# Reordering the start-up and the turn between two batches in a one-core transformer block

**Profiler page.** The page is one execution under the profiler, slowest core; times in us unless marked ns, Lnnn a source line. Parts: engine busy times, 40 slices in busy tenths (PEclk is TensorE's granted clock), DMA queues, the critical chain, the costliest instruction groups (busy, mean ns, idle before and its releaser), DMA issues.

```text
span 1740.5 us, 25932 instructions
## 1 busy us (share of the span) xinstructions
PE 1683.4 (97%) x8577; PEld 1431.1 (82%) x8577; DVE 1051.9 (60%) x1801; ACT 669.6 (38%) x1333; POOL 772.6 (44%) x562
## 2 busy tenths in 40 slices
PE   6899999999999998999999999998899999999998
PEld 4678888888888887888888888886567888888886
DVE  6466676767766767667676776766663333333335
ACT  5554444544444444454454444446421111111111
POOL 2465555754556554565565555737430220220200
PEclk8999999999999999999999999998999999999999
DMA  7654455435444756444544454446100010000002
GB/s 278 212 123 115 116 126 127 119 97 142 113 125 109 216 138 189 126 113 108 140 108 116 121 125 124 109 106 203 50 37 1 37 37 0 36 36 0 0 0 96
DMA packets 82226, 181.71 MB, mean 104 GB/s; under 512 B 18897, under 2 KB 18921, under 8 KB 81406
## 3 DMA queue, kind: packets, MB, share of 16 engines
q1 hardware_dynamic: 82174, 181.04, 38.1%
HBM read 69.81 MB, written 10.50 MB: 46 GB/s over the span
## 4 chain that ended last, share of the span: by engine, by line
PE 89%; DVE 4%; DMA 2%; ACT 2%; SPq 1%; issue 1%; POOL 0%; DVEq 0%; ACTq 0%
PE ps_x L1473 20%; PE ps_x L1475 20%; PE ps_x L1474 20%; PE ps_s L1545 11%; PE ps_s L1473 6%; PE ps_s L1475 6%; PE ps_s L1474 6%; SPq L396 1%; DVE st L991 1%; DMA wmod_a<-w_mod 1%; DVE acc L1108 1%; DMA rows_scratch<-gate_T 0%; DMA wo_raw<-w_attn 0%; DMA pT_lo<-turned 0%; PE ps_s L1508 0%
## 5 line engine op out<-in xcount | busy, mean ns | idle before, releaser
L601 POOL TENSOR_TENSOR pT_lo<-pT_lo,pT_hi 128x512 fp32r<-128x512 f32 (+2 forms) x320 | 368.1, 1188 | 305.8 <-ACT pT_hi L760 305.8
L754 ACT ACTIVATE probs<-ps_s,nmax 128x1024 f32<-128x1024 f32 (+7 forms) x256 | 189.7, 741 | 351.1 <-DVE nmax L1084 347.1
L1094 DVE STREAM_TRANSPOSE turned<-probs 128x1024 f32<-128x1024 f32 (+7 forms) x256 | 191.3, 762 | 21.6 <-ACT probs L754 20.8
L1473 PE MATMUL ps_x<-hT_hi,wqk_hi 128*128 128x512 f32 x512 | 200.3, 391 | 1.2 <-DVE acc L1108 1.2
L1475 PE MATMUL ps_x<-hT_hi,wqk_lo 128*128 128x512 f32 x512 | 199.4, 389 | 0.0
L1474 PE MATMUL ps_x<-hT_lo,wqk_hi 128*128 128x512 f32 x512 | 199.3, 389 | 0.0
L1084 DVE TENSOR_REDUCE nmax<-ps_s 128x1 f32<-128x1024 f32 (+7 forms) x256 | 194.0, 758 | 8.7
L1108 DVE SCALAR_TENSOR_TENSOR acc<-ps_x,rinv,acc 128x512 f32<-128x512 f32 x256 | 177.4, 735 | 0.4 <-PE ps_x L1475 0.4
L760 ACT ACTIVATE pT_hi<-pT_lo 128x512 fp32r<-128x512 f32 (+2 forms) x320 | 159.6, 577 | 42.8 <-DMA pT_lo<-turned 42.6
L1296 DVE SCALAR_TENSOR_TENSOR hid<-ps_s,bgu,hid 128x512 f32<-128x512 f32 x48 | 36.0, 751 | 223.2 <-PE ps_s L1475 223.2
L563 POOL TENSOR_TENSOR w_gd_hi<-wf_land,ones 128x2048 fp32r<-128x2048 f32 x7 | 25.2, 3603 | 306.8 <-PE ps_x L1475 306.4
(11 more groups left out here) (180 smaller groups left out, 3999.0 us busy)
## 6 DMA issues: line engine op xcount, KB each, us to landing
pT_lo<-turned SPq DMA_DIRECT2D x512, 128.0 KB, 2.4
pT_lo<-turned SPq DMA_DIRECT2D x512, 64.0 KB, 2.0
wqk_raw<-w_attn SPq DMA_DIRECT2D x32, 512.0 KB, 3.7
wf_land<-w_routed SPq DMA_DIRECT2D x6, 1538.0 KB
wv_raw<-w_attn SPq DMA_DIRECT2D x16, 512.0 KB, 4.5
wo_raw<-w_attn SPq DMA_DIRECT2D x32, 256.0 KB, 3.2
wmod_b<-w_mod SPq DMA_DIRECT2D x4, 1024.0 KB, 9.6
acc<-x_in SPq DMA_DIRECT2D x4, 1024.0 KB, 8.3
```

Of the source, the lines that this page charges most:

```text
L601: nc.gpsimd.tensor_tensor(p_part(pT_lo, g, part), p_part(pT_lo, g, part).bitcast(F32), p_part(pT_hi, g, part).bitcast(F32), ALU.subtract). ...
L754: nc_act.activation(probs_tile(i).rearrange("p (a n) -> p a n", n=n), score_tile(i), ACT.Exp, bias=nmax[:, i:i + 1], accum_out=rsum[:, par ...
L1094: v.transpose(turned[g][:, :, 0:i + 1, i % TPG, :].rearrange("p c j i -> p j c i"), probs_tile(i).rearrange("p (j c k) -> p j c k", c=4, k ...
L1473: mm(out, stat[0], mov[0], start=first, stop=False)
```

**Old kernel.**

| what | value |
|---|---|
| median of 3 runs | 1749.11 us (1748.72 to 1749.36) |
| the profiled execution | 1742.31 us, span 1740.5 us |
| mean granted TensorE clock | 0.986 of full |
| TensorE (PE) busy | 1683.4 us, 97% |
| VectorE (DVE) busy | 1051.9 us, 60% |
| ScalarE (ACT) busy | 669.6 us, 38% |
| GpSimd (POOL) busy | 772.6 us, 44% |

**Reference program.**

```python
mod = (silu(c) @ wmod).reshape(2, 6, 1, -1)
sa, ca, ga, sb, cb, gb = (mod[:, i] for i in range(6))
ga = (2 * (ga >= 0) - 1) * maximum(abs(ga), 0.25)        # gb alike
h = layernorm(x) * (1 + ca) + sa
k, q, v = (einsum('ihd,bpd->biph', W, h) for W in (W_K, W_Q, W_V))   # 16 heads of 128
attn = softmax(causal_masked(q @ k.T) / sqrt(128))
x = x + ga * einsum('df,bqf->bqd', W_O, flat(attn @ v))
h = layernorm(x) * (1 + cb) + sb
x = x + gb * (shared_experts(h) + routed_experts(h))
```

**Patch.** It has three parts. At the start the load of the second group of rows is issued ahead of the first head's weights; the statistics of three of its tiles are taken before the modulation columns are copied, whose matmuls run after one transposed chunk and not after three; the fourth group's statistics come earlier and its apply is done by GpSimd. The gate rows and the first head's output weights are sent before the second batch's rows are stored, and `scale_wo(0, 0)` with its split comes at the end of the first unit. In slot H a third order of banks (CHANGE) is used, output tiles stand between the value projections, and the finished rows are stored, measured and replaced two tiles at a time; the last pair is measured in slot H + 1. The rest of the diff passes the new order through (`par % 2`, `par != 1`) and counts semaphores anew.

```diff
-            "q0 z1 z0 o4 o5 o6 Q1 K1 K0 o7 o0 o1 o2 o3")]
+            "q0 z1 z0 o4 o5 o6 Q1 K1 K0 o7 o0 o1 o2 o3",
+            "q0 z1 v0 z0 o4 o5 v1 o6 v2 o7 v3 o0 Q1 o1 K1 K0 o2 o3")]
+        CHANGE = 2
+        PAIRS = [4, 6, 0, 2]
...
 # SyncE
             load_mod(1, wmod_a[:, 1])
+            sp.dma_start(x_sb[:, 1], tiles(x_in, 1)).then_inc(x_loaded[1], 16)
             load_head(wqk_raw[:, :, :, :].rearrange("p k c n -> p (k c n)"), 0, 0, wqk_loaded, 2)
-            sp.dma_start(x_sb[:, 1], tiles(x_in, 1)).then_inc(x_loaded[1], 16)
...
-            store_h1(0)
             sp.wait_ge(bank_emptied, GATES + 1)
             sp.dma_start(rows_dram.rearrange("v b (c p) -> (v b c) p", p=P), gate_T[:, :]).then_inc(rows_stored, 16)
-            store_h1(1)
             sp.wait_ge(rows_stored, 16)
             sp.dma_start(ga_row[:, :], rows_dram[0, 0:1, :].to_broadcast([P, D])).then_inc(ga_loaded, 16)
             load_head(wo_raw[:, :], 0, 3, wo_loaded)
+            store_h1(0)
+            store_h1(1)
...
-            slot(H, 2, 0, (H // 2 + 1, 2), between=gate_b1)
-            sp.wait_ge(bank_emptied, first_of(H, 0) + PLACE[0]["o7"] + 1)
-            sp.dma_start(tiles(x2_dram, 1), acc[:, TPG:QT, :]).then_inc(x2_stored[1], 16)
-            sp.wait_ge(bank_emptied, first_of(H, 0) + PLACE[0]["o3"] + 1)
-            sp.dma_start(tiles(x2_dram, 0), acc[:, 0:TPG, :]).then_inc(x2_stored[0], 16)
+            def store_x2(k):
+                t = PAIRS[k]
+                sp.wait_ge(bank_emptied, first_of(H, CHANGE) + PLACE[CHANGE][f"o{t + 1}"] + 1)
+                sp.dma_start(x2_dram[0, t * P:(t + 2) * P, :].rearrange("(t p) d -> p t d", p=P), acc[:, t:t + 2, :]) \
+                  .then_inc(x2_stored[k], 16)
+            def load_x_b1(k):
+                t = PAIRS[k]
+                sp.wait_ge(x2_stored[k], 16)
+                sp.wait_ge(ln_stat, TPG * TG + 2 * k + 2)
+                sp.dma_start(acc[:, t:t + 2, :], x_in[1, t * P:(t + 2) * P, :].rearrange("(t p) d -> p t d", p=P)) \
+                  .then_inc(x_b1_loaded[k], 16)
+            load_wo(H, 0)
+            load_wv(H // 2 + 1, 2)
+            gate_b1()
+            move_probs(H, 1)
+            store_x2(0)
+            move_probs(H, 0, before_last=lambda: sp.wait_ge(wqk_split, H + 2))
+            load_qk(H + 2, 2, waited=True)
+            store_x2(1)
+            load_x_b1(0)
+            store_x2(2)
+            load_x_b1(1)
             load_wo(H + 1, 1)
-            for k in range(2):
-                sp.wait_ge(x2_stored[1 - k], 16)
-                sp.wait_ge(ln_stat, TPG * (TG + k + 1))
-                sp.dma_start(acc[:, TPG * (1 - k):TPG * (2 - k), :], tiles(x_in, NG + 1 - k)).then_inc(x_b1_loaded[1 - k], 16)
-            slot(H + 1, 3)
+            store_x2(3)
+            load_x_b1(2)
+            move_probs(H + 1, 1)
+            load_x_b1(3)
+            move_probs(H + 1, 0, before_last=lambda: sp.wait_ge(wqk_split, H + 3))
+            load_qk(H + 3, 3, waited=True)
...
 # GpSimd
+            pool.wait_ge(ln_shift, TG)
+            for t in range(TPG):
+                nc.gpsimd.tensor_scalar(x_b1[:, 1, t], x_b1[:, 1, t], rstd[:, TG - 1, t:t + 1], shift[:, TG - 1, t:t + 1],
+                                        ALU.mult, ALU.add).then_inc(x3_ready, 1)
...
-            split_wo(0, None)
             split_wv(1, V_3 + 1)
+            split_wo(0, None)
...
 # ScalarE
             layer_norm_apply(2, x_b1[:, 0], x_b1[:, 0])
-            layer_norm_sd(3)
             start_proj(FIRST_Q1, Q1)
+            layer_norm_sd(3)
...
-            layer_norm_apply(3, x_b1[:, 1], x_b1[:, 1])
...
 # VectorE, slot
+                def finished(k):
+                    t = PAIRS[k]
+                    dve.wait_ge(bank_emptied, at + PLACE[par][f"o{t + 1}"] + 1)
+                    tile_stats(TG + k // 2, acc[:, t - t % TPG:t - t % TPG + TPG], (t % TPG, t % TPG + 1))
...
+                if par == CHANGE:
+                    out(6)
+                    values(2)
+                    T(1)
+                    T(0)
+                    out(7)
+                    values(3)
+                    finished(0)
+                    out(0)
+                    proj("Q1", Q1)
+                    finished(1)
+                    out(1)
+                    proj("K1", K1)
+                    proj("K0", K0)
+                    finished(2)
+                    out(2)
+                    out(3)
+                    return
+                after_0()
...
 # VectorE, start
             copy_row(ROW_1, 1)
+            dve.wait_ge(x_loaded[1], 16)
+            tile_stats(1, x_sb[:, 1], range(TPG - 1))
             modulation_columns(COLS_01, 0)
-            stats(1, x_sb[:, 1])
+            tile_stats(1, x_sb[:, 1], [TPG - 1])
+            group_var(1)
...
+            stats(3, x_b1[:, 1])
             copy_row(ROW_GA, 2)
             start_proj(FIRST_Q0, Q0)
             copy_row(ROW_GB, 3)
-            stats(3, x_b1[:, 1])
...
             row_max(0, 6)
-            scale_wo(0, 0)
             turn(0, 7, first=True)
...
             modulation_columns(COLS_34, 1)
+            scale_wo(0, 0)
...
-            slot(H, 0, 1, after_high=x2_high, after_low=x2_low)
+            slot(H, CHANGE, 1)
+            def last_finished():
+                dve.wait_ge(bank_emptied, first_of(H, CHANGE) + PLACE[CHANGE]["o3"] + 1)
+                tile_stats(TG + 1, acc[:, 0:TPG], (2, 3))
+                group_var(TG)
+                group_var(TG + 1)
+            slot(H + 1, 1, 1, out_ready=lambda t: dve.wait_ge(x_b1_loaded[PAIRS.index(t - t % 2)], 16),
+                 after_0=last_finished)
...
 # TensorE, slot
+                if par == CHANGE:
+                    v(1)
+                    out(6)
+                    v(2)
+                    out(7)
+                    v(3)
+                    out(0)
+                    proj("Q1", U + 1, Q1)
+                    out(1)
+                    proj("K1", U + 1, K1)
+                    proj("K0", U + 1, K0)
+                    out(2)
+                    out(3)
+                    return
...
 # TensorE, start
-            start_transpose(0, (0, 1, 2))
+            start_transpose(0, (0,))
             pe.wait_ge(parts_ready, 1)
             mod_columns(COLS_01, 0, ROW_1)
-            start_transpose(0, (3,))
+            start_transpose(0, (1, 2, 3))
```

More of the change, by code:

```diff
@@ L220, in first_of @@
         def first_of(U, par):
-            return 16 * U + 2 * par + 3
+            return 16 * U + 2 * (par % 2) + 3
         def bank_of(par, name):
-            return ps_x[(2 * par + 3 + PLACE[par][name]) % 4][:, :]
+            return ps_x[(2 * (par % 2) + 3 + PLACE[par][name]) % 4][:, :]
         def rounded_before(U, par):
-            return 8 * U + (3 if par else 1)
+            return 8 * U + (3 if par == 1 else 1)
         SLOT_31 = first_of(ATT - 1, 1)
@@ L273, in block_kernel @@
         acc_loaded = sem("acc_loaded")
-        x_b1_loaded = [sem(f"x_b1_loaded{g}") for g in range(NG)]
+        x_b1_loaded = [sem(f"x_b1_loaded{k}") for k in range(len(PAIRS))]
         ln_stat = sem("ln_stat")
@@ L281, in block_kernel @@
         xn_ready = sem("xn_ready")
+        x3_ready = sem("x3_ready")
         lnT_done = sem("lnT_done")
@@ L314, in block_kernel @@
         rinv_ready = sem("rinv_ready")
-        x2_stored = [sem(f"x2_stored{g}") for g in range(NG)]
+        x2_stored = [sem(f"x2_stored{k}") for k in range(len(PAIRS))]
         xb_loaded = [sem(f"xb_loaded{k}") for k in range(2)]
@@ L608, in slot @@
                 if pair is not None:
-                    split_wv(pair, at + PLACE[0]["v3"] + 1)
+                    split_wv(pair, at + PLACE[par]["v3"] + 1)
                 split_probs(U, 1)
@@ L626, in _ @@
             split_qk(1, FIRST_K0 + 1)
+            split_wv(1, V_3 + 1)
             split_wo(0, None)
-            split_wv(1, V_3 + 1)
             split_probs(0, 1)
@@ L635, in _ @@
             slot(H - 1, 1)
-            slot(H, 0, pair=H // 2 + 1)
+            slot(H, CHANGE, pair=H // 2 + 1)
             slot(H + 1, 1)
@@ L687, in split_up @@
                   .then_inc(up_split, 1)
-            pool.wait_ge(xn_ready, NLN * TPG)
+            pool.wait_ge(xn_ready, (NLN - 1) * TPG)
             pool.wait_ge(F_started, NT)
@@ L754, in softmax_exp @@
                 nc_act.activation(probs_tile(i).rearrange("p (a n) -> p a n", n=n), score_tile(i), ACT.Exp,
-                                  bias=nmax[:, i:i + 1], accum_out=rsum[:, par, i:i + 1]).then_inc(exp_done, 1)
+                                  bias=nmax[:, i:i + 1], accum_out=rsum[:, par % 2, i:i + 1]).then_inc(exp_done, 1)
             def p_round(U, g):
@@ L777, in v @@
                 def v(k):
-                    if par == 0:
+                    if par != 1:
                         v_round(use(f"v{k}"), k, bank_of(par, f"v{k}"), use("z0" if k == 0 else f"v{k}") + 1)
@@ L840, in _ @@
             layer_norm_apply(2, x_b1[:, 0], x_b1[:, 0])
```

(53 more changed lines are left out.)

**Outcome.** The kernel now needs 0.63% less time.

The changed kernel takes 1738.13 us (median of 4 runs, 1737.06 to 1739.42) against 1749.23 us for the kernel before (4 runs, 1748.72 to 1749.51). The ratio is 0.9937, with a 95% interval of 0.992 to 0.9954: 11.1 us faster, where 16.5 us were forecast. The profiled execution took 1738.93 us.

What follows compares the result with a forecast made beforehand. TensorE was taken to bound the kernel (97% busy), so gains come only where it idles or runs at a reduced clock: 3 + 0.5 + 7.5 + 5.5 = 16.5 us, from 1749.1 to 1732.6 us, range 1727 to 1740.

Steps and rivals of the forecast that it cites:

- the turn: From batch one to batch two: spreading statistics and accumulator reload by pairs returns most of 5.3 us idle; counted 5.5 us.
- The start: Everything before the turn: earlier second-group tiles, fourth apply on GpSimd, first output weights' scaling last; counted 3, 0.5 and 7.5 us.
- the last pair's statistics: In the middle of the next slot on a busy VectorE, with the aggregations: may cost 1 us back.
- The output weights: First output weights' scaling: with gate rows first and scaling last, TensorE's 6.6 us wait vanishes, plus 1 us clock; 7.5 us.
- The opening: Kernel's beginning: modulation columns ready almost 2 us sooner, second group's tiles about 3 us sooner; counted 3 us.
- The fourth group: Before the first scores: moving its 2.93 us apply from ScalarE to GpSimd shortens ScalarE's queue; at most 0.5 us.
- scenario for a slower kernel: GpSimd apply delays first scores 6 us, stores delay probability moves 10 us, turn 5 us: 1754 us; slower by over 0.2%: 0.02.

**Why the prediction was right in direction and its sum too large.**

The kernel went from 1749.2 to 1738.1 us. The prediction, 1732.6 us with a range of 1727 to 1740, had the direction, and the measured time lies within its range; its sum was 16.5 us where 11.1 were measured. The main cause of the measured gain is the turn between the batches: with that part alone the kernel took 1737.6 us (ratio 0.9948, 0.9929 to 0.9967), and the stretch from the first row maximum of slot H (VectorE's first reduction of that slot's scores) to that of slot H+2 fell from 78.83 to 71.44 us. The start, forecast as the larger part, brought little: with it alone the kernel took 1744.0 us (ratio 0.9982, 0.9965 to 0.9999).

**The turn, forecast at 5.5 us: right in mechanism, too small.** The forecast was most of 5.3 us of idle time and 1 us of clock, less 1 us for the last pair's statistics; that makes 5.3 us at most and not 5.5. Taking statistics and reloading the accumulator by pairs removed TensorE's waits of 4.9 us for exponentials and 1.2 us for the accumulator, and the reduced clock that followed them (0.81 between 660 and 670 us, now 1.00). It gave 7.4 us, of which the waits account for 5.7. The 1 us set aside for the last pair's statistics in the middle of the next slot did not show: TensorE waits 0.4 us in all from 590 to 740 us.

**The output weights, forecast at 7.5 us: right within slot 0, but the step stopped there, and this is the one that failed most.** The change sends the gate rows and the first output weights ahead of the second batch's stores and scales the weights later; the forecast was a wait of 6.6 us and 1 us of clock (7.6, put as 7.5). Slot 0 did become 8.0 us shorter, and the 6.6 us wait for the value rounding vanished. But 3.2 us went back in slot 1, and 4.5 us in a kernel that had this reordering alone (slot 1 took 38.82 us against 34.34), so that it was only 3.3 us ahead when slot 2 began. The chain of waits of the changed kernel, start us, length us and what, shows the new wait:

```profile
86.00 0.63 SPq L402
86.63 0.04 issue
86.67 5.56 DMA pT_lo<-turned
92.23 0.02 issue
...
92.31 0.19 ACT pT_hi L792
...
93.27 2.48 ACT pT_hi L792 x5
95.75 1.10 ACT probs L786 x2
```

In the DMA view of the changed kernel from 55 to 100 us (size, then median us from issue to landing) the sixteen larger moves take 8.9 us each; in the kernel before, in the same stretch, it was 3.9 us:

```profile
acc<-x_in SPq DMA_DIRECT2D x2, 1024.0 KB, 11.4
pT_lo<-turned SPq DMA_DIRECT2D x16, 128.0 KB, 8.9
pT_lo<-turned SPq DMA_DIRECT2D x16, 64.0 KB, 2.0
```

In the kernel before:

```profile
pT_lo<-turned SPq DMA_DIRECT2D x16, 128.0 KB, 3.9
```

The stores of the second batch's rows were moved behind the gate rows, so 4 MB of stores, the next weights and the 2 MB of the accumulator now form one unbroken queue (DMA share 1.02 to 1.04 from 60 to 90 us; before, it was 0.45 between 70 and 80). The first moves of probabilities stand at its end. ScalarE takes the rounding of those moves ahead of slot 1's first exponential, so it waits 6.4 us, and TensorE with it 6.2 us. This is shown by two kernels. With the accumulator's load issued after those moves, they took 3.9 us each and ScalarE began 7.5 us sooner, but VectorE then waited 6.2 us for the load. With the load also waited for only at its first use, the time was 1731.2 us, and slot 2 began 6.6 us earlier than in the changed kernel. The prediction had these late moves only in its scenario for a slower kernel and gave them no price in the sum. The Trainium skill, "DMA: Bandwidth & Descriptors", section "Queues, rings and completion order", says that the descriptors which one issuing engine puts on a DMA engine are consumed in ring order. The traces agree: moves of 128 KB took 8.9 us behind the accumulator's 2 MB and 3.9 us ahead of them.

**The opening, forecast at 3 us: wrong.** The second group's load was to come sooner, three of its tiles to be measured in VectorE's idle time, and the modulation columns' matmuls to run ahead of three transposed chunks. The second group's tiles came no sooner (TensorE takes the first at 26.02 us, before at 25.75), and the columns were copied 0.35 us earlier, not 2 us: their 16 small matmuls took 3.55 us instead of 2.29, and the addition that follows on VectorE took 1.76 us instead of 0.17. GpSimd was splitting the first weights at that moment (18.38 to 20.73 us), as the reordered load had delayed them from 13.64 to 16.41 us. The columns' gain was thus lost again by the time ScalarE began the first affine, at 20.80 us against 19.56. The second group's standard deviation stands behind it on ScalarE and came at 23.28 us against 22.42, so its tiles were no sooner; TensorE's wait for them fell from 6.1 to 4.6 us only because TensorE came to it later. The longer matmuls go with the new order. The kernel before has this in place of 3.55 us for 16 of them and 2.80 us for 12 transposes:

```profile
16.81 2.29 PE L1498 MATMUL ps_x<-add_parts,mod_rows 128*128 128x2 f32 x16
18.97 0.64 PE L1508 MATMUL ps_s<-ident,x_sb 128*128 128x128 f32 x4
```

All five kernels that have it show 3.54 or 3.55 us, and 2.80 us for the 12 transposes behind them; the three without it show 1.84 to 2.29 us, and 0.63 or 0.64 us for the 4 transposes behind. Twelve transposes take 2.82 us at 14 us and 1.48 us at 39 us in the kernel before. TensorE thus worked at about half its pace through the whole new opening, while in the old one it had left that pace by the end of the columns. The profile prints a granted clock of 1.00 for both stretches, so that this was the clock is not shown, nor is what held the pace down. All in all the opening is neutral: with it, but with the fourth group as before, slot 0 begins at 57.40 us, against 57.09 in the kernel before.

**The fourth group, forecast at 0.5 us gained: it cost 3.5 us in the profiled execution.** Its GpSimd apply was cheap, 3.02 us for four tiles, not the 3 us a tile that the slower scenario feared. But its statistics, 2.46 us, now stand ahead of the copies of the gate rows, so the second gate row is copied at 41.21 us and not at 38.09; TensorE waits 0.7 us for it, and right behind that short idle and the small matmuls it fell to half clock for nearly 7 us (0.86 from 42 to 44 us, 0.50 to 50 us), in which each of K1's matmuls took 0.63 us instead of 0.39. With the fourth group handled as before, both are gone. In the other three kernels that had the new order (the start alone, and the two with the accumulator loaded later) the half clock was about half as long and slot 0 began at 59.2 us, 1.8 us later instead of 3.5. The median of the kernel without it, 1738.9 us, shows no gain from leaving it out.

Read at the first row maximum of slot 2, one profiled execution each, the parts of the start come to 3.25 us for the output weights (the kernel with them alone), 0.14 us more for the opening (the kernel with the whole change except the fourth group's) and 2.31 us lost by the fourth group: 1.1 us instead of 11. The split depends on the order of adding, as a kernel that begins slot 0 later also waits less for the moves in slot 1. The turn gave 7.4 us instead of 5.5, and by the first addition to the output sum F, at the head of the expert part, there are 1.2 us more, whose cause is open: 9.6 us.

The measured 11.1 us is 1.5 us more. All six experiments, too, are 1.3 to 3.2 us further below the kernel before in their medians than at that landmark, which fits a profiled execution of the kernel before that was one of its quick ones; no trace here shows a slower one, so this stays open. The medians can't share the gain out: the turn alone is 11.4 us faster and the start alone 5.0 us, together more than the whole change.

That the time fell within the range is partly luck. The start was put 10 us too high, and the turn, the stretch behind it and the open 1.5 us, of which the sum had nothing or too little, made good nearly half of that.

**What to carry to other kernels.**

When a wait for a transfer is removed by sending it first, ask what now goes behind it: list everything that shares the queue, in bytes, until the next small transfer on the critical path, and put large loads that are needed late (here the accumulator) after it, with the wait at the first use and not ahead of the whole stage. Pieces of work that pile up at a stage's boundary are worth spreading by halves or quarters into stretches where their engine idles. A gain read at one landmark is only a gain if it is still there at the next.

**What the runs showed of the hardware.**

**The same idle can or cannot cost the clock.** In the expert part TensorE waits 2.8 us for the same instruction of VectorE, between 1280 and 1290 us, in both the changed kernel and the one with the turn alone. Windows of the changed kernel:

```profile
1280.00:1290.00 10.00, 7.21 (x26) 4.89 (x26) 10.00 (x8) 2.77 (x6) 8.51 (x4) 0.79 0.02 6
1290.00:1300.00 10.00, 10.00 (x20) 5.69 (x20) 2.32 (x4) 0.00 (x0) 0.00 (x0) 0.50 0.37 151
1300.00:1310.00 10.00, 10.00 (x36) 7.28 (x34) 1.89 (x3) 2.41 (x4) 0.00 (x0) 0.85 0.01 2
```

The same windows with the turn alone, which reached the expert part within 0.7 us of the same time:

```profile
1280.00:1290.00 10.00, 7.21 (x35) 5.33 (x34) 10.00 (x7) 3.37 (x6) 9.92 (x5) 1.00 0.00 0
1290.00:1300.00 10.00, 10.00 (x40) 6.91 (x39) 4.38 (x6) 0.69 (x1) 0.65 (x1) 1.00 0.44 157
1300.00:1310.00 10.00, 9.92 (x38) 6.14 (x36) 4.46 (x7) 1.73 (x3) 0.00 (x0) 1.00 0.01 2
```

The first fell to 1.2 GHz (0.50) for some 17 us and the second stayed at 2.4 GHz; the expert part took 516.6 and 510.5 us. In untouched code that is 6.1 us, more than half of what the whole change is worth, so spans of single profiles must not be compared here. The eight profiles line up by this. All have the wait of 2.8 us, and with a mean granted clock from 1270 to 1320 us of 1.00 (turn alone) the expert part took 510.5 us, with 0.97 (two kernels, the one before among them) 510.3 and 511.9, with 0.90 (two) 513.5 and 513.6, with 0.83 (three, the changed kernel among them) 515.3 to 517.0. The Trainium skill, "TensorE: Matmul & The Clock Gate", section "What's actually happening", says that the gate's monitor runs on its own and isn't reset when a kernel starts, so that the moment of the change varies. The traces fit that, but do not show that it is the reason.

**Small VectorE instructions beside GpSimd.** Instructions on 8 or 16 columns that take 0.17 to 0.18 us by themselves took 0.61 to 1.76 us while GpSimd ran on tiles in SBUF. Not all do: the reciprocal at 48.44 us in the changed kernel took 0.20 us beside GpSimd, as it does by itself. The Trainium skill, "SBUF — State Buffer", section "SBUF: two separate sides", says that VectorE and GpSimd share a pair of ports that one instruction locks for its whole length, so that the other engine blocks; on VectorE's side this holds for an instruction in a two-port mode or with two inputs in SBUF. The traces agree: the addition of 1.76 us ends at 20.76 us, and GpSimd's split at 20.73. Of the four gate instructions the last two, which read two tiles, last 1.22 and 1.20 us, about the length of one GpSimd instruction of the split (4.99 us for four). Which mode the one-input instructions ran in is not shown.
